# Row shares carried with the gathered rows, first-block norms made at the end of the phase ahead, and a reordered end of a quantised phase

**Profiler page.** How to read it: one execution, slowest core, us unless ns; L and a number is a source line. 1 busy time by engine, 2 the same in 40 slices (tenths; PEclk the granted TensorE clock), 3 DMA queues, 4 the chain that set the end, 5 groups by cost and what they waited for, 6 DMA issues and landing times. The chain is left out here.

```text
span 1908.1 us, 37265 instructions
## 1 busy us (share of the span) xinstructions
PE 1433.8 (75%) x9237; PEld 1174.5 (62%) x9247; DVE 1320.1 (69%) x4612; ACT 777.9 (41%) x1945; POOL 778.9 (41%) x872
## 2 busy tenths in 40 slices
PE   4999969897899999948745554486443884876876
PEld 3788757776899999946533332365433663544554
DVE  3888767785555555559968887587774554785786
ACT  2777723332333333312237888454222331332322
POOL 1222136765244444421139999311564664110110
PEclk9999979999999999979976666598555997796555
DMA  5111001113211111123300000122212222331000
GB/s 221 40 44 38 12 19 39 44 41 76 78 52 54 52 54 53 51 71 114 107 1 1 0 0 0 34 88 87 76 37 60 75 72 65 100 100 39 23 33 34
DMA packets 95261, 104.18 MB, mean 55 GB/s; under 512 B 12757, under 2 KB 70759, under 8 KB 94281
## 3 DMA queue, kind: packets, MB, share of 16 engines
q1 hardware_dynamic: 78512, 67.58, 12.0%
q0 software_dynamic: 12928, 26.60, 4.2%
q10 hardware_dynamic: 3736, 9.07, 1.4%
HBM read 69.66 MB, written 33.54 MB: 54 GB/s over the span
## 5 line engine op out<-in xcount | busy, mean ns | idle before, releaser
L1901 POOL DMA_INDIRECT routed_back<-i_result,i_dest x140 | 135.1, 965 | 208.4 <-ACT i_result L1994 185.0
L2027 DVE TENSOR_TENSOR i_hid<-i_silu,i_bank_u 128x512 f32<-128x512 f32 x140 | 96.3, 688 | 149.3 <-ACT i_silu L1989 149.3
L1394 POOL DMA_INDIRECT routed_rows_in<-f_rows,f_row_slot x128 | 126.6, 989 | 71.1 <-issue 60.0
L1989 ACT ACTIVATE i_silu<-i_bank_g 128x512 f32<-128x512 f32 x140 | 83.7, 598 | 139.6 <-PE i_bank_u L1952 139.6
L1963 PE MATMUL i_bank_y<-down_sb,i_hid 128*128 x1120 | 136.5, 275 | 0.3 <-issue 0.3
L1963 PEld LDWEIGHTS i_bank_y<-down_sb,i_hid 128*128 128x128 f32 x1120 | 130.4, 192 | 0.6 <-issue 0.6
L1952 PE MATMUL i_bank_g<-i_x_hi,i_mine 128*128 128x256 f32 x560 | 114.2, 296 | 2.5 <-DVE i_x_lo L2015 2.5
L1952 PE MATMUL i_bank_u<-i_x_hi,i_mine 128*128 128x256 f32 x560 | 107.6, 285 | 0.0
L2022 DVE CAST i_mine<-f_parts 128x2048 fp32r x70 | 85.7, 1226 | 10.6 <-PEq L1531 10.2
L1636 ACT ACTIVATE f_silu<-f_bank_g 128x512 f32<-128x512 f32 x64 | 38.3, 598 | 128.8 <-PE f_bank_u L1573 128.8
L1807 POOL DMA_INDIRECT routed_back<-j_result,j_dest x72 | 70.5, 979 | 46.1 <-issue 21.8
(11 more groups left out here) (408 smaller groups left out, 4544.1 us busy)
## 6 DMA issues: line engine op xcount, KB each, us to landing
i_rows<-routed_rows_in SPq DMA_DIRECT2D x70, 129.0 KB
b_returned_y<-routed_back SPq DMA_DIRECT2D x32, 256.0 KB, 3.5
j_rows<-routed_rows_in SPq DMA_DIRECT2D x72, 64.5 KB
x_sb<-in_x SPq DMA_DIRECT2D x16, 256.0 KB, 2.8
a_ctxT<-in_ctxT SPq DMA_DIRECT2D x16, 256.0 KB, 2.7
b_ctxT<-in_ctxT SPq DMA_DIRECT2D x16, 256.0 KB, 2.8
c_ctxT<-in_ctxT SPq DMA_DIRECT2D x16, 256.0 KB, 2.8
c_ctx<-in_ctx SPq DMA_DIRECT2D x16, 256.0 KB, 2.8
```

Of the source, the lines that this page charges most:

```text
L1394: pool.indirect_dma_start(out=self.r.rows_in, out_offset=bass.IndirectOffsetOnAxis(ap=index, axis=0), in_=rows[:, c, p, t, :], in_offset=N ...
L1901: pool.indirect_dma_start(out=routed.back, out_offset=bass.IndirectOffsetOnAxis(ap=dest[:, q, a:a + 1], axis=0), in_=result[:, q % 2, a, : ...
L1989: act.activation(silu[:, k, :, :], bank_g[k][:, :].rearrange("p (a n) -> p a n", a=2), ACT.Silu).then_inc(silu_done, 1)
L2027: dve.tensor_tensor(hid[:, p, k, :, :], silu[:, k, :, :], bank_u[k][:, :].rearrange("p (a n) -> p a n", a=2), ALU.mult)\
```

**Timings so far.**

| | us |
|---|---|
| median of 3 runs (lowest, highest) | 1909.8 (1907.34, 1913.86) |
| the profiled execution, its span | 1909.97, 1908.1 |
| busy PE, DVE, ACT, POOL | 1433.8, 1320.1, 777.9, 778.9 |
| 484 to 840 (phase i): busy PE, ACT, POOL of 356 | 346.56, 129.68, 148.37 |
| 872 to 970 (phase b): busy PE, DVE of 98 | 78.41, 87.44 |
| 1024 to 1196 (phase h): busy POOL, DVE, ACT of 172 | 164.53, 146.90, 142.03 |

**Task.**

```python
x = x + gated_cross_attention(norm(x), ctx)             # a
x = x + swiglu_experts(norm(x))                         # f, i
x = x + sigmoid_attention(norm(x), ctx)                 # b
x = x + quantised_ffn(norm(x))                          # h
x = x + softmax_attention(norm(x), ctx) @ W_out + b_out # c
x = x + best_expert(norm(x))                            # g, j
x = x + masked_attention(norm(x), ctx)                  # d
x = x + expert_affine(norm(x))                          # e

# swiglu_experts: the softmax of the two best logits weighs two experts of seven
top_vals, top_idx = top_k(x @ router_w.T, 2)
top_w = softmax(top_vals)
mixed = sum_over_two(top_w * (silu(x @ wg) * (x @ wu)) @ wd) + shared_expert(x)

# quantised_ffn: two linear layers with rounded inputs and ternary weights
h = gelu(bitlinear(layernorm(x, ln1_w, ln1_b), w1, b1))
out = bitlinear(layernorm(h, ln2_w, ln2_b), w2, b2)     # h has 512 columns
```

**Patch.**

1. The scattered rows get a 130th column with the share. Phase i multiplies each result by its row's share when ScalarE copies it out of PSUM (two operations for 128 columns in place of one for 256), and phase b adds the two results of a block with two plain additions of 512 columns in place of eight fused multiply-adds of 128.
2. Phases f, g, c and e have norms that are allocated once for the kernel. The statistics and the scaling of their first block or two run in the phase ahead, on VectorE and GpSimd, before its last residual; behind the barrier the phase begins with the transposes.
3. At the end of phase h the last block's gelu and statistics come a step earlier, VectorE multiplies and adds the second norm's weights for two of the four tiles and GpSimd for the other two, and scales, rounding and turning are done in halves.
4. Buffers of phase i lie in the memory of the rows of phase f.

```diff
class Norm: (PairNorm has the same three, with two blocks' statistics and scaling)
+    def first_powers(self, pool):
+        self.power(pool, 0)
+        self.power(pool, 1)
+    def begin(self, dve):
+        self.statistics(dve, 0)
+    def follow(self, dve):
+        self.normalise(dve, 0, 0, None, 0)
+        self.statistics(dve, 1)
...
phase a, vector:
+            res.early["f"].begin(dve)
             difference(NB - 1)
             mix(NB - 1)
+            res.early["f"].follow(dve)
             residual(NB - 1)
...
phases c and d, vector (ahead is g's norm in c, e's in d):
                 maximum(s, p)
+                if n == NB - 1:
+                    ahead.begin(dve)
...
             for i in range(NB - lag, NB):
+                if i == NB - 1:
+                    ahead.follow(dve)
                 residual(i)
...
phase f, vector (c, e and g alike):
-            ln.statistics(dve, 0, 0)
-            normalise(0, 0, 0)
-            normalise(1, 1, 0)
+            dp.mark(dve, 0, 0, 0, rows)
+            dp.mark(dve, 1, 1, 0, rows)
             ln.statistics(dve, 2, 1)
...
-                dve.tensor_scalar(routed.share[:, 0, tiles(i)], th[:, :], 0.5, 0.5, ALU.mult, ALU.add)
-                dve.tensor_scalar(routed.share[:, 1, tiles(i)], th[:, :], -0.5, 0.5, ALU.mult, ALU.add).then_inc(share_done, 1)
+                dve.tensor_scalar(rows[:, 0, q, :, D + 1], th[:, :], 0.5, 0.5, ALU.mult, ALU.add)
+                dve.tensor_scalar(rows[:, 1, q, :, D + 1], th[:, :], -0.5, 0.5, ALU.mult, ALU.add).then_inc(share_done, 1)
...
phase f, gpsimd:
                 pool.wait_ge(twin_done, s + 1)
+                pool.wait_ge(share_done, s + 1)
                 dp.scatter(pool, s, q, rows)
...
phase i, scalar:
-                act.activation(result[:, p, :, :], bank_y[p][:, 0:WIDE].rearrange("p (a d) -> p a d", a=SUB), ACT.Copy).then_inc(result_done, 1)
+                for a in range(SUB):
+                    op = act.activation(result[:, p, a, :], bank_y[p][:, bass.ts(a, D)], ACT.Copy, scale=share[:, q, a, 1:2])
+                op.then_inc(result_done, 1)
...
Returned.add (phase b; phase d keeps the old form):
+        if k == 2:
+            xb = self.res.x[:, tiles(i), :]
+            dve.tensor_tensor(xb, xb, self.y[:, q, 0, :, :], ALU.add).then_inc(self.first_added, 1)
+            dve.wait_ge(self.first_added, i + 1)
+            dve.tensor_tensor(xb, xb, self.y[:, q, 1, :, :], ALU.add).then_inc(self.added, 1)
...
phase h, gpsimd:
-            hidden_affine(NB - 1, 1, range(TB))
+            hidden_affine(NB - 1, 1, range(2))
+            res.early["c"].first_powers(pool)
...
phase h, scalar, step:
                 normalise(s, p)
+                if n == NB - 2:
+                    gelu(s + 1, 1 - p, range(TB))
                 if n >= 1:
                     quantise_hidden(s - 1, 1 - p)
...
phase h, vector, step and end:
                 if n >= 1:
                     hidden_scales(s - 1, 1 - p)
+                if n == NB - 2:
+                    for t in range(TB):
+                        hidden_stats(s + 1, t)
+                    hidden_moments(s + 1)
+                if n == NB - 1:
+                    last_affine()
                 if n >= 2:
                     residual(s - 2, p)
...
-            hidden_scales(NB - 1, 1)
+            last_scales(0)
+            last_scales(1)
+            dve.wait_ge(f2_done, NB + 1)
             residual(NB - 2, 0)
+            res.early["c"].begin(dve)
+            res.early["c"].follow(dve)
             residual(NB - 1, 1)
...
+            def last_affine():
+                for t in range(2, TB):
+                    dve.wait_ge(norm_done, (NB - 1) * TB + t + 1)
+                    dve.tensor_tensor(u[:, 1, t, :], u[:, 1, t, :], res.row("L1_ffn_ln2_w"), ALU.mult).then_inc(weighed_too, 1)
+                    dve.wait_ge(weighed_too, t - 1)
+                    dve.tensor_tensor(u[:, 1, t, :], u[:, 1, t, :], res.row("L1_ffn_ln2_b"), ALU.add).then_inc(u_too, 1)
```

More of the change, by code:

```diff
@@ L128, in powers, with later_powers @@
             self.power(pool, i)
+    def later_powers(self, pool):
+        with pool.Fori(2, NB) as i:
+            self.power(pool, i)
+    def first_powers(self, pool):
[6 more added lines that the diff above has]
+        self.statistics(dve, 1)
     def normalise(self, dve, i, p, free_sem, free_count):
@@ L178, in statistics, with first_powers, begin, follow @@
         dve.tensor_scalar(self.var[:, :], self.moments[:, :, 1], EPS, None, ALU.add).then_inc(self.var_done, 1)
+    def first_powers(self, pool):
+        self.power(pool, 0)
+    def begin(self, dve):
+        self.statistics(dve, 0, 0)
+    def follow(self, dve):
+        self.normalise(dve, 0, 0, 0, None, 0)
+        self.normalise(dve, 1, 1, 0, None, 0)
     def power(self, pool, m):
@@ L792, in phase_context_attention @@
     ph = Phase(nc, name)
-    ln = Norm(nc, ph, sem, res)
+    ln, ahead = (Norm(nc, ph, sem, res), res.early["e"]) if projects_queries else (res.early["c"], res.early["g"])
     returned = Returned(nc, ph, sem, res, res.routed2) if projects_queries else None
@@ L843, in _ @@
         def _(pool):
-            ln.powers(pool)
+            if returned:
+                ln.powers(pool)
+            else:
+                ln.later_powers(pool)
+            ahead.first_powers(pool)
         @block.tensor
@@ L1021, in step @@
                     residual(s - lag)
-            for i in range(2):
-                if returned:
+            if returned:
+                for i in range(2):
                     returned.add(dve, i, i, 0)
-                ln.statistics(dve, i)
-                ln.normalise(dve, i, i, xT_ps, i - 1)
+                    ln.statistics(dve, i)
+                    ln.normalise(dve, i, i, xT_ps, i - 1)
+            else:
+                ln.normalise(dve, 1, 1, xT_ps, 0)
             query(0)
@@ L1079, in _ @@
         def _(pool):
-            ln.power(pool, 0)
-            with pool.Fori(1, NB) as i:
-                ln.power(pool, i)
+            ln.later_powers(pool)
         @block.tensor
@@ L1273, in __init__ @@
         rows = (experts + 1) * REGION
-        self.rows_in = nc.dram_tensor(f"{name}_rows_in", (rows, WIDE_ROW), F32).ap()
+        self.rows_in = nc.dram_tensor(f"{name}_rows_in", (rows, self.width), F32).ap()
         self.blanks = (experts * span + self.spare) // P
@@ L1279, in sb @@
             return ctx.enter_context(nc.sbuf_tensor(f"{name}_{n}", shape, dt))
-        self.share = sb("share", [P, choices, TILES])
+        self.share = sb("share", [P, TILES]) if choices == 1 else None
         self.tile_expert = sb("tile_expert", [P, self.tiles], I32)
@@ L1479, in add @@
                 xt = self.res.x[:, bass.ds(i * TB + t, 1), :].rearrange("p a d -> p (a d)")
-                op = dve.scalar_tensor_tensor(out=xt, in0=self.y[:, q, c, t, :], scalar=self.r.share[:, c, bass.ds(i * TB + t, 1)], in1=xt,
+                op = dve.scalar_tensor_tensor(out=xt, in0=self.y[:, q, c, t, :], scalar=self.r.share[:, bass.ds(i * TB + t, 1)], in1=xt,
                                               op0=ALU.mult, op1=ALU.add)
@@ L1511, in route_swiglu @@
     gate_raw, up_raw, down, router = res.gate0, res.up0, res.down0, res.router0
-    rows = ph.sb("rows", [P, 2, 4, TB, WIDE_ROW])
-    ln = PairNorm(nc, ph, sem, res, rows[:, 0, :, :, :])
-    blanks = gate_raw[:, :, :].rearrange("p e n -> p (e n)")[:, 0:routed.blanks * WIDE_ROW].rearrange("p (a w) -> p a w", w=WIDE_ROW)
+    rows, ln = res.norm_rows, res.early["f"]
+    blanks = gate_raw[:, :, :].rearrange("p e n -> p (e n)")[:, 0:routed.blanks * routed.width].rearrange("p (a w) -> p a w", w=routed.width)
     spare = up_raw[:, :, :].rearrange("p e n -> p (e n)")
@@ L1874, in run_swiglu @@
     down = res.down0
-    rows = ph.sb("rows", [P, 2, SUB, WIDE_ROW])
-    dest, dest_done = ph.sb("dest", [P, 4, SUB], I32), sem("i_dest_done")
+    rows = ph.sb("rows", [P, 2, SUB, routed.width])
+    dest, dest_done = ph.sb("dest", [P, 4, SUB, 2], I32), sem("i_dest_done")
+    share = dest[:, :, :, :].bitcast(F32)
     x_hi, x_lo = ph.sb("x_hi", [P, 2, WIDE], F32R), ph.sb("x_lo", [P, 2, WIDE], F32R)
     mine = ph.sb("mine", [P, 2, 4, H0], F32R)
-    silu, hid = ph.sb("silu", [P, 2, 2, WIDE]), ph.sb("hid", [P, 2, 2, 2, WIDE])
+    free = res.norm_rows[:, :, :, :, :].rearrange("p c q t w -> p (c q t w)")
+    silu = free[:, 0:4 * WIDE].rearrange("p (k a n) -> p k a n", k=2, a=2)
+    hid = free[:, 4 * WIDE:12 * WIDE].rearrange("p (b k a n) -> p b k a n", b=2, k=2, a=2)
     result = ph.sb("result", [P, 2, SUB, D])
@@ L1892, in keep_destinations @@
                 waits_end(pool, res)
-                pool.tensor_copy(dest[:, q, :], destinations(rows[:, q % 2, :, D])).then_inc(dest_done, 1)
+                pool.tensor_copy(dest[:, q, :, :], destinations(rows[:, q % 2, :, D:D + 2])).then_inc(dest_done, 1)
             def give_back(j, q):
@@ L1900, in give_back @@
                 for a in range(SUB):
```

(51 more changed lines are left out.)

41 lines of the change are left out of this document (23 added, 18 removed).

**Forecast.** The prediction took VectorE to bound phase b and TensorE phase i. Gains of 17 (additions), 17 (phase starts) and 2 us (end of h) sum to 36, giving 1874 us, between 1864 and 1889 in 8 cases of 10.

**Effect.** Change in run time: -1.4%.

The changed kernel takes 1883.05 us (median of 4 runs, 1882.53 to 1886.6) against 1908.57 us before, 25.5 us less. The ratio is 0.9864, with a 95% interval of 0.9843 to 0.9885. The profiled execution took 1883.13 us, its span is 1881.2 us.

What follows compares the result with a forecast made beforehand.

Steps and rivals of the forecast that it cites:

- Additions in phase b: Phase b, VectorE: two plain additions take about 1.45 us instead of 2.57, about 1.1 us per block, 17 us over 16 blocks.
- Starts of four phases: Norms moved ahead of the barrier let TensorE start sooner: 4.5 us for f, 3 c, 5.5 g, 3.9 e, some 17.
- End of h: Last rounding comes about 4.5 us sooner, but c's statistics and scaling precede the last residual, so only about 2 us kept.
- Phase i: TensorE is the limit, busy 346.56 of 356 us, ScalarE 129.68, so the second copy per tile should cost nothing.
- The way to the other side: Phase i: scaled copies and their share wait delay the silu half a microsecond in 70 tiles, costing 35 us, ending at 1909.

**Why the prediction held in its time and missed in its terms.**

The forecast was 1874 us, between 1864 and 1889, a gain of 36 us on the 1909.8 us known then; the kernel takes 1883.05 us, 25.5 us less than the 1908.57 of before. The direction and the range held. That the range held is in part luck: it took in a loss of 11.7 us that the sum had at nothing, and the starts of the phases gave some 5 us more than their terms, which made up for part of it. The main cause of the outcome is two gains and one loss: phase b is bound by VectorE and its shorter additions take 14.6 us off it; the norms made ahead of the barrier and the reordered end of phase h take about 24 us off the phases that they touch; and phase i, where the shares are now applied, takes 11.7 us more (369.4 us instead of 357.7).

- **Additions in phase b, forecast as 17 us.** Right in its mechanism. With the plain additions put alone into the kernel before, it took 1895.89 us, 12.7 less, and phase b was as short as in the changed kernel. The term was too large by 2.4 us: the additions take 1.56 us instead of the 1.45 assumed, so a block gives back 1.00 us and not 1.1, and only 14 of the 16 blocks add inside the loop.
- **Starts of four phases, forecast as 4.5, 3, 5.5 and 3.9 us for f, c, g and e.** The transposes do start with the barrier's release. c gave 2.4 us and was held by the load of its context, as said. g gave 7.3: its first transposes come 6.4 us sooner after the residual of c. In e the first router products come 3.4 us sooner after the residual of d (7.6 us instead of 11.0). As a whole e gives 1.9 in this pair of traces, but 4.0 on average of four kernels with its early norm (149.3 to 152.8 us) and four without (153.4 to 156.7), so its term of 3.9 was right. The granted clock of e's first 50 us, 0.53 here and 0.57 before, is not the reason for the 1.9: another kernel with the early norm took 150.6 us with 0.53 as well. f gave 10.5, 6 more than forecast. Its first gate product comes 9.8 us after the last residual of a instead of 16.3, and that residual lost 0.3 us where 1.5 were charged; the other 4 us came in its run, where the granted clock was 0.97 instead of 0.89 in the first 57.6 us. With f's norm alone moved back behind the barrier, phase f took 218.6 us instead of 209.8, and its run 202.4 instead of 200.0 with a clock of 0.92. So the part that the sum did not have is about 2 us of the run by the norm's place, with the clock as the likely reason, and up to 2 more that stay open. The two levels of the clock are 1.2 and 2.4 GHz; 0.97 is nearly all of the stretch at the upper one.
- **End of h, forecast as 2 us.** It gave 1.7. The last rounding ends 4.6 us sooner in the phase, 4.5 were forecast (1215.43 before and 1196.84 after, counted from the starts of h at 972.53 and 958.52), and c's norm does stand ahead of the last residual, up to 1203.06.
- **Phase i, forecast as free. This is the step that failed.** The prediction argued from shares of busy time: TensorE busy 346.56 of 356 us, ScalarE 129.68, so a longer copy on ScalarE would be hidden. But TensorE's rows come by a loop that passes through that copy: result copy, two scatters and the copy of the destinations on GpSimd in that order, row load, transposes, product. Each turn of the loop takes in a period of two tiles, 9.9 us, and had only 0.05 to 0.09 us of room. The pair of scaled copies takes 0.63 us and the one it replaced 0.39. With the destinations copied ahead of the scatters and both scaled copies kept, the kernel took 1871.28 us and phase i 356.5; with one unscaled copy and the shares left out, 1873.97 us and 360.6. Put alone into the kernel before, the scaled pair cost 6.4 us (1914.95 us against 1908.5), and two unscaled copies, which take 0.45 us, cost nothing (1908.73 against 1908.64). The way to the other side named in the prediction was this mechanism's neighbour: the copies do cost time per tile, 0.17 us instead of the half microsecond named, and by the rows that come late, not by a silu held back. About half of the loss needs another part of the change as well. The traces show 0.10 us of it in the same loop: the change counts a semaphore up between ScalarE's waits and the copy, so that the wait for the product is an instruction of its own, and the copy starts 0.17 us after the last product instead of 0.08. The 0.34 us of both, less the room, are the 0.29 us per period, some 10 us over 35 periods, that the phase lost. The other 2 are lost in two tiles behind a stall of 2.2 us that GpSimd has ahead of one scatter in both kernels: TensorE stood longer there, and its 16 next products took 3.56 us instead of 2.05, with a granted clock of 0.66 instead of 1.00. The 0.10 us were not taken out alone.

Without the loss in phase i the forecast would have been 3 us too high: 1871.28 us was measured with the one order on GpSimd changed.

Two statements of the Trainium skill bear on this. The Trainium skill, ScalarE: Activation LUTs, in the chapter "ACT is a hardware spline evaluator" under "What ACT_TABLE_LOAD costs", says that each pointer operand of one value per partition adds about 93 ns to an activation. The trace agrees: the copy of 128 columns takes 277 ns plain and 367 ns with its scale read from SBUF.

The Trainium skill, DMA: Bandwidth & Descriptors, in the section "Anatomy of one DMA — SWDGE (gpsimd) path", puts most of a fixed cost of about 2 us, for a transfer that GpSimd issues, down to the confirmation that the last byte has landed. This case agrees in size, with a median of 2.2 us from the issue of a scatter of results by GpSimd to its landing, and no run here shows what it consists of.

The row loads of the loop, 130 KB each and issued by SyncE, take a median of 2.2 us as well.

**What to carry to other kernels.**

Before calling an engine's extra work free because another engine is 97% busy, follow the buffer that feeds the busy one round its whole loop, through every engine's program order, and compare its length with the periods it has. A queue in program order joins things that have nothing to do with each other: here the copy that frees an input buffer stood behind the scatters of an earlier result, and moving it ahead of them gave back all that the scale had cost. A fused multiply-add per tile can be traded for plain additions of a whole block if the factor is applied where an engine has room, but the factor's own cost there belongs in the sum.

**What the runs showed that was not expected.**

- Two copies of 128 columns on ScalarE take 0.45 us as a pair where one of 256 takes 0.39, and 0.63 us when each reads a scale from SBUF; the split costs 0.06 us and the two scales 0.18.
- TensorE's stall shows up neither as a wait for the rows nor for ScalarE: 10.7 us in 31 waits are put down to "issue", ahead of the product behind the transposes. In the changed kernel the register load of 0.30 us in between starts 0.4 us or more ahead of the transposes where there is no gap, and at most 0.24 us ahead of them where there is one.
- The same loop hands on any delay on GpSimd: at one scatter of the 140 it stalls for 2.2 us in all kernels read, and TensorE then waits 1.5 to 2.2 us for rows, except with the destinations copied first, where the stall costs nothing.
- An instruction more ahead of a copy counts like a longer copy: where the wait for the product is an instruction of its own on ScalarE, the copy starts 0.10 us later, and the loop had 0.05 to 0.09 us of room.
- A shorter idle stretch of TensorE ahead of a dense phase (3.0 us instead of 8.1) was paid back twice: with f's norm alone moved back behind the barrier, the start of f lost 6.4 us and its run 2.4, with a granted clock of 0.92 instead of 0.97 in the first 57.6 us of the run.
